# ACT scales y and POOL adds own_x three pairs ahead, and eight turns leave the pairs

### What is the reference?

```
# x: (256, 128, 32, 32) f32; _ln_c: over the channels, _ln_t: over the last axis of the tokens
x = x + bn(leaky_relu(lam * einsum('bchw,ckh->bckw', ln_c(x), P)))   # bn: over all 256 images
t = to_tokens(x)                                   # (256, 1024, 128)
n = ln_t(t)
probs = softmax(n @ gate_w.T + gate_b, axis=tokens)        # 64 experts
topv, topi = top_k(probs, 8)                       # per image and expert, over the tokens
pooled = sum_k topv * n[topi]                      # one row per image and expert
o = gelu([pooled, 1] @ weight1) ; o = [o, 1] @ weight2     # per expert
t = t + scatter_add(topi, o * topv)
x = from_tokens(t)
```

### Which lines change?

The scaling and adding run for pair p + 3 in round p instead of p + 2, and both engines begin one round earlier. x1_sum has eight semaphores instead of four. DVE turns 12 images instead of 10 before the batch norm, 7 instead of 5 behind it, 4 in the first round (p = -1) and one in each of the rounds 0 to 8; before, it was one in each round from -1 to 12, and two in the rounds 2, 6 and 10. In a round with several turns the first stands before the first image's statistics, as before, and the others behind the second's, where before they stood between the first's and the maximum.

```diff
-EARLY_TURNS = 10
-BN_TURNS = 5
-MORE_TURNS = (2, 6, 10)
+EARLY_TURNS = 12
+BN_TURNS = 7
+FIRST_TURNS = 4
...
 def turned_by(p):
     first = EARLY_TURNS + BN_TURNS
-    return first if p < -1 else min(B, first + p + 2 + sum(1 for i in MORE_TURNS if i <= p))
+    return first if p < -1 else min(B, first + FIRST_TURNS + p + 1)
...
-        x1_sum = [sem(f"x1_sum{i}") for i in range(4)]
+        x1_sum = [sem(f"x1_sum{i}") for i in range(8)]
...
             for p in range(start, NP + 3):
-                step(p, first=p + 2 < NP, early=0 <= p + 1 < NP, mid=0 <= p < NP, late=1 <= p <= NP,
+                step(p, first=p + 3 < NP, early=0 <= p + 1 < NP, mid=0 <= p < NP, late=1 <= p <= NP,
...
                     n = 2 * q + b
-                    wait_for(pe, x1_sum[n % 4], 16 * (n // 4 + 1))
+                    wait_for(pe, x1_sum[n % 8], 16 * (n // 8 + 1))
...
                 if early:
                     copy_x1(p + 1, 0)
                 if first:
-                    scaled_y(p + 2, 0)
+                    scaled_y(p + 3, 0)
                 if early:
                     copy_x1(p + 1, 1)
                 if first:
-                    scaled_y(p + 2, 1)
+                    scaled_y(p + 3, 1)
...
-            run_phase2(step2, -2)
+            run_phase2(step2, -3)
...
                 if early_turn < late_turns:
                     turn_y(early_turn)
                 if early:
                     stats(p + 1, 0)
-                for n in range(early_turn + 1, late_turns):
-                    turn_y(n)
                 if mid:
...
                 if early:
                     stats(p + 1, 1)
+                for n in range(early_turn + 1, late_turns):
+                    turn_y(n)
...
-                    pool.dma_start(slot(n), own_x[n, :, :], accum_op=ALU.add).then_inc(x1_sum[n % 4], 16)
+                    pool.dma_start(slot(n), own_x[n, :, :], accum_op=ALU.add).then_inc(x1_sum[n % 8], 16)
...
                 if first:
-                    add(p + 2, 0)
+                    add(p + 3, 0)
                 if early:
                     rstd(p + 1, 0)
                 if first:
-                    add(p + 2, 1)
+                    add(p + 3, 1)
                 if early:
                     rstd(p + 1, 1)
...
-            run_phase2(step2, -2)
+            run_phase2(step2, -3)
```

More of the change, by code:

```diff
@@ L414, in wait_summed @@
         def wait_summed(eng):
-            for i in range(4):
-                wait_for(eng, x1_sum[i], 16 * (B // 4))
+            for i in range(8):
+                wait_for(eng, x1_sum[i], 16 * (B // 8))
         def run_phase2(step, start):
             for p in range(start, NP + 3):
-                step(p, first=p + 2 < NP, early=0 <= p + 1 < NP, mid=0 <= p < NP, late=1 <= p <= NP,
+                step(p, first=p + 3 < NP, early=0 <= p + 1 < NP, mid=0 <= p < NP, late=1 <= p <= NP,
                      later=2 <= p <= NP + 1, last_=3 <= p)
```

### Where does the old version spend its time?

The page is one execution under the profiler, slowest core; times in us unless marked ns, Lnnn a source line. Parts: engine busy times, 40 slices in busy tenths (PEclk is TensorE's granted clock), DMA queues, the critical chain, the costliest instruction groups (busy, mean ns, idle before and its releaser), DMA issues.

```text
span 1095.2 us, 37466 instructions; the slowest of 8 cores (1080.6 to 1095.2 us)
## 1 busy us (share of the span) xinstructions
PE 611.6 (56%) x14241; PEld 496.5 (45%) x14241; DVE 866.3 (79%) x1981; ACT 748.5 (68%) x1447; POOL 722.4 (66%) x1636
## 2 busy tenths in 40 slices
PE   0045455546555555555455566547788777566473
PEld 0035444545544445444454454436677764333221
DVE  5789999999999999999999996867888961111184
ACT  2669989999999999999999997345656641000010
POOL 3868898898999999989989995046777750000000
PEclk9997866775777766778766655568989998988697
DMA  8966664655566465465475530056677759999899
GB/s 261 270 191 213 222 220 174 227 218 198 205 232 220 169 235 229 157 247 218 168 253 200 172 142 4 4 89 143 144 138 148 171 148 270 312 310 317 271 354 348
DMA packets 70079, 224.78 MB, mean 205 GB/s; under 512 B 4300, under 2 KB 8268, under 8 KB 69772
## 3 DMA queue, kind: packets, MB, share of 16 engines
q1 hardware_dynamic: 58156, 187.77, 50.4%
q0 software_dynamic: 4608, 16.78, 9.0%
q10 hardware_dynamic: 7136, 17.83, 4.6%
HBM read 196.15 MB, written 26.08 MB: 203 GB/s over the span
## 4 chain that ended last, share of the span: by engine, by line
DMA 28%; DVE 27%; PE 13%; ACT 12%; issue 11%; POOL 6%; ACTq 1%; DVEq 1%; SPq 0%; POOLq 0%
DVE arena_s L962 15%; DMA arena_g<-rest_tiles 9%; DVE arena_s L996 8%; DMA arena_g<-own_x 7%; DMA arena_w<-weight 6%; ACT arena_g L803 6%; PE ps L568 4%; DMA arena_w<-rest_tiles 3%; POOL arena_g L1181 2%; ACT pooled L778 2%; PE ps L630 2%; DMA arena_g<-own_tiles 2%; DVE arena_g L1144 2%; PE ps L748 2%; ACT arena_w L778 1%
## 5 line engine op out<-in xcount | busy, mean ns | idle before, releaser
L582 PE MATMUL ps<-arena_g,arena_w 64*64 64x128 f32 x5376 | 245.6, 350 | 214.0 <-ACT arena_w L778 87.3
L582 PEld LDWEIGHTS ps<-arena_g,arena_w 64*64 64x64 f32 x5376 | 225.4, 179 | 236.1 <-issue 236.0
L1181 POOL TENSOR_SCALAR arena_g<-arena_w,arena_s 128x128 f32<-128x128 f32 x568 | 245.4, 454 | 4.4 <-POOL arena_s L1173 4.4
L1181 POOL TENSOR_SCALAR arena_g<-arena_g,arena_s 128x128 f32<-128x128 f32 x568 | 244.7, 456 | 0.5 <-POOL arena_s L1173 0.5
L803 ACT ACTIVATE arena_g<-arena_w,arena_s 128x128 f32<-128x128 f32 x448 | 180.7, 492 | 18.2 <-POOL arena_s L1173 18.2
L803 ACT ACTIVATE arena_g<-arena_g,arena_s 128x128 f32<-128x128 f32 x448 | 180.0, 487 | 6.6 <-POOL arena_s L1173 6.4
L962 DVE BATCH_NORM_STATS2 arena_s<-arena_g 128x6 f32<-128x256 f32 x512 | 170.0, 409 | 14.6 <-DMA arena_g<-rest_tiles 13.6
L962 DVE BATCH_NORM_STATS2 arena_s<-arena_w 128x6 f32<-128x256 f32 x512 | 169.9, 410 | 13.2 <-DMA arena_w<-rest_tiles 13.2
L568 PE MATMUL ps<-arena_g,arena_w 32*32 32x128 f32 x5632 | 111.1, 358 | 85.1 <-ACT pooled L778 53.1
L996 DVE BATCH_NORM_STATS2 arena_s<-arena_w 128x6 f32<-128x512 f32 x224 | 136.1, 670 | 1.8 <-ACT arena_w L778 1.8
L568 PEld LDWEIGHTS ps<-arena_g,arena_w 32*32 32x32 f32 x5632 | 87.1, 122 | 106.8 <-issue 99.6
(11 more groups left out here) (149 smaller groups left out, 1003.7 us busy)
## 6 DMA issues: line engine op xcount, KB each, us to landing
arena_g<-rest_tiles SPq DMA_DIRECT2D x28, 2048.0 KB, 14.6
arena_w<-rest_tiles SPq DMA_DIRECT2D x27, 2048.0 KB, 9.1
arena_w<-weight SPq DMA_DIRECT2D x32, 1024.0 KB, 13.8
arena_g<-own_x POOLq DMA_DIRECT2D x31, 512.0 KB, 6.0
out<-arena_g ACTq DMA_DIRECT2D x31, 512.0 KB, 11.6
arena_w<-own_tiles SPq DMA_DIRECT2D x4, 2048.0 KB, 8.9
arena_g<-own_tiles SPq DMA_DIRECT2D x4, 2048.0 KB, 12.4
m_scratch<-arena_w SPq DMA_DIRECT2D x16, 512.0 KB, 2.9
```

The lines of the kernel that those rows point to most:

```text
L582: last = pe.matmul(half[2 * S * c:2 * S * c + 2 * S, at:at + 2 * COLS - 1:2], both[rows, j * QUADS + q, :], z[g % 2][rows, :, :, (4 * q + ...
L1181: last = pool.tensor_scalar(home(n)[:, k, :, :], raw(n)[:, k, :, :], r[:, s:s + 1], nmr[:, s:s + 1], ALU.mult, ALU.add)
```

### How fast was the old version?

| what | value |
|---|---|
| time, median of 3 runs | 1094.01 us (1091.53 to 1094.18) |
| the profiled execution | 1096.82 us, span 1095.2 us |
| spans of the 8 cores | 1080.6 to 1095.2 us |
| busy share of the span | PE 56%, DVE 79%, ACT 68%, POOL 66% |
| transposes of pair 0 and of pair 15 start | 721.32 us, 881.43 us |
| batch norm's bias of the first image known, ACT scales it | 713.67 us |

### What was predicted before the run?

It took the chain through the own_x transfer (10.5 us a pair) as bound, then DVE: 9 x 0.9 + 6 x 1.4 = 16.5 us, less 3 (opening) and 1.5 (clock), 12 gained: 1082 us, between 1074 and 1090.5.

### What happened to the run time?

| what | before | after |
|---|---|---|
| time, median of 4 runs each | 1092.77 us | 1079.22 us |
| the profiled execution, its span | 1096.82 us, 1095.2 us | 1079.55 us, 1077.9 us |
| first transpose of pair 0 to the last of pair 15, median of the 8 cores (range) | 161.8 us (159.5 to 163.7) | 150.2 us (148.0 to 151.3) |
| first transpose of pair 0, median of the 8 cores | 717.2 us | 715.2 us |
| from the last transpose to the end of the span, median of the 8 cores | 209.2 us | 206.3 us |

What follows compares the result with a forecast made beforehand.

Steps and rivals of the forecast that it cites:

- closed chain: Pairs: ACT copy, ACT scaling, own_x transfer, PE's next transpose; 10.5 us a turn, ceasing to bind at three pairs ahead.
- The terms listed for the chain: PE transpose 1.08, copy 0.04 and 0.88, ACT scaling 1.24, gaps 0.54, DMA 6.40, and 0.14; given as 10.5 us.
- next bound: DVE's row in the pairs: 8.85 us with one turn, 7.6 without; with waits, 9.8 and 9.3 us estimated.
- a mean of 10.7 us a pair: Pace before the change, from about 160 us for the transposes of pairs 0 to 15.
- the 0.9 of a pair with a turn: Gain in us for each of the nine pairs that keep a DVE turn, estimated at 9.8 us after.
- the 1.4 of one without: Gain in us for each of the six pairs without a DVE turn, estimated at 9.3 us after.
- the 3 us taken off for the opening: First pair: three turns (3.7 us) now stand there, first transfers waited for as before; about 3 us less gain.
- its six pairs without a turn: Pairs left without a DVE turn after the change, estimated at 9.3 us each and counted as 6 x 1.4.
- The turns put before and behind the batch norm: Turns moved before and into the batch norm's chain, filling time in which DVE waits; counted as nothing.
- The prediction's way to a longer time: Denser pairs bring clock 0.84 to all pairs; with added opening turns, 1096 us; chance of slower 0.04.
- the 1.5 us taken off for the clock: Deduction from the gain in the pairs, for pairs running at a lower clock: 1.5 us.
- The price put on that way: PE in the pairs needs over 10.5 us each if clock 0.84 holds for all of them.

### Why was the prediction right?

**What bound the pairs.** The prediction named a closed chain: ACT copies an image's transpose, then scales the next pair's image, a DMA adds own_x to it, and PE's next transpose waits for that, 10.5 us around. That was right, and it is the main cause of the result: with the scaling and adding three pairs ahead and nothing else the kernel took 1084.34 us against 1093.11, while with the turns moved alone it took 1092.87. PE's waits for own_x, 12.3 us in 84 us on the slowest core before, went to nothing with the change. The terms listed for the chain add up to 10.3 us; the missing 0.2 is the time from the end of the transpose at 842.49 to the copy at 842.68. When ACT scaled each image one place earlier, at the old distance, the kernel took 1088.54 us. So the copy ahead of the scaling makes a part of the 10.5 us; in that kernel's trace the transfer stays in the chain, issued behind POOL's subtraction.

**The turns.** It counted DVE as next bound, 9.8 us for a pair with a turn of an image's y on DVE and 9.3 without. Both missed: the pairs take 9.48 us with a turn and without. The bound was another, POOL's order: it waits for ACT's scaling, issues a transfer, takes a root, issues again, takes the second root, and only then DVE may go on. With POOL's two reciprocal roots ahead of its two issues the pairs fell to 9.15 and 9.03 us and the time to 1075.24 us. The prediction had the wait of DVE's product for both roots, but gave it no term of its own. The misses partly cancel: steady pairs with a turn 0.3 us shorter than forecast, those without 0.2 us longer.

**What the turns are worth.** Alone nothing that the time shows; beside the longer distance 1084.34 us becomes 1079.22. That 5 us is uncertain, as the intervals of the two ratios to the kernel before (0.9901 to 0.9942 and 0.987 to 0.9905) touch; in the stage of the pairs it is 2.3 us, 152.5 to 150.2. The trace of the kernel with the distance alone shows from where: a round with two turns takes 10.4 or 10.5 us instead of 9.48, and on some cores the next one 10.9. Which part of it comes from fewer turns and which from their place behind the second statistics was not tried.

The Trainium skill, Perfetto Trace Analysis, section Identifying the Most-Contended Engine, says to take the engine with the highest occupancy first. Here that is DVE, 79% of the span, and taking work off its row in the pairs gave a ratio of 1.0003: a closed chain of waits ruled there. The Trainium skill, Perfetto Trace Analysis, section Optimization Strategy, says to look for what blocks an engine's gaps and to make that dependency start sooner, and this is what the distance did.

**Steady pairs and opening.** The gain was priced from a mean of 10.7 us a pair before. That mean holds the slower opening; from pair 5 to pair 15 the pairs took 10.49 us before and 9.48 after, so a steady pair gained 1.0 us, and not the 0.9 of a pair with a turn or the 1.4 of one without. For those ten pairs the forecast counts 11.5 us (5 x 0.9 and 5 x 1.4); in the median of the cores they gained 10.1. For the first five it counts 5.0 less the 3 us taken off for the opening, 2.0 us; they gained 1.3, from 52.9 to 51.6 us. One of its six pairs without a turn is among them, though only five have none: the sixth is the first pair, in which four turns stand. The turns are not all that holds the opening: with both roots ahead of the issues and the same turns, the first five pairs took 48.5 us. The turns put before and behind the batch norm, priced at nothing, show no cost: pair 0 starts at 715.2 us after the change and at 715.8 in the kernel with the distance alone, which leaves those turns where they were (before, 717.2; medians of the cores, which lie 10 us and more apart in each).

**The clock.** The prediction's way to a longer time was a lower clock in denser pairs. It did not come: the granted clock was 1.00, the level of 2.4 GHz, in 778 to 862 us on all eight cores after, with PE busy for 70.73 us of 84 on the slowest; before it was 0.96 to 1.00, with PE busy for 67.21. In 722 to 757 us, the opening, it was 0.74 to 0.90 over the cores after and 0.74 to 0.95 before. So the 1.5 us taken off for the clock have no counterpart in the steady pairs, and in the opening the change can't be seen to have moved it. The price put on that way, over 10.5 us of PE a pair, does not come out of its row either: at 0.84 PE was busy 17.84 us for two pairs, 8.9 us a pair.

**The sum.** 12 us were forecast and 1082 us; 13.6 us and 1079.22 were measured. That the stage of the pairs, 11.6 us shorter, comes so near the 12 is in part luck: the steady pairs gained 1.4 us less than counted and the first five 0.7 less, and the 1.5 us for the clock were not lost. What the 13.6 have beyond that stage is left open, as the parts ahead of it and behind it differ by as much from one execution to another.

### What carries over to other kernels?

Where an in-order engine starts a transfer behind work that waits for the previous transfer, the loop of the two can be the pace, as here; start it one round earlier, and look for the loop before taking work off the busiest engine. After such a step look at once at the order within the next engine's row: putting what others wait for (here the roots) ahead of what nobody waits for yet (here the issues) gave another 4 us. Work that costs nothing one can measure while a chain rules, like the double turns, can begin to cost when the chain is gone.

### What did the runs show of the hardware?

An issue on POOL shows as 0.93 us in the trace (17 of them, 15.8 us, after the change), but POOL's next operation begins 0.64 to 0.96 us after it in the steady pairs, so that is what it takes of the row, as far as the trace times POOL; and where it stands in that row mattered. The Trainium skill, DMA: Bandwidth & Descriptors, section SWDGE vs HWDGE vs iDMA, ties accumulation in a transfer to GpSimd's queue; the trace agrees in that all 16.78 MB of own_x go through the software queue, and no run tried another. The transfers of own_x grew as the pairs came closer, in the median of the cores from 6.1 us before to 6.4 after the change and 7.1 with the roots ahead of the issues, where two transfers are issued one behind the other. On the slowest cores the DMA engines' share rose from 0.70 to 0.80 with the change. With three pairs ahead the longer transfers cost nothing: PE waited for none of them.
